# Two attentions of narrow heads: first scores given out by a table of counts, with none around the turning of the tops, which comes one and three steps later

## The chip, the cores and the metric

One core of a Trainium2 chip runs the whole program. Its engines are PE (TensorE: matrix products and, by a product with the identity, transposes), DVE (VectorE), ACT (ScalarE), POOL (GpSimd) and SP (SyncE, which issues DMAs here). Each runs its own instructions in the order in which they are written and waits on semaphores for the others. The metric is the time of one execution on the device, in microseconds (us).

## What is computed

The program is eight layers in a row on 2048 tokens of width 128 (two sequences of 1024). Two of them are attentions with 16 heads of 8 numbers each. The first leaves out blocks of 64 keys by a threshold, the second is causal. Cut to what matters:

```python
# blocked ("L2"): which key blocks a query block sees, then softmax, then a second threshold
scores = jnp.einsum('bhid,bhjd->bhij', q, k) * SCALE
scores = jnp.where(full_mask, scores, -jnp.inf)
attn = jax.nn.softmax(scores, axis=-1)
...
out = jnp.einsum('bhij,bhjd->bhid', attn, v)
# causal ("L3")
att = jnp.einsum('bhqd,bhkd->bhqk', q, k) * (1.0 / np.sqrt(D))
att = jnp.where(causal[None, None], att, NEG_BIG)
att = jax.nn.softmax(att, axis=-1)
y = jnp.einsum('bhqk,bhkd->bhqd', att, v)
```

A softmax needs the largest score of each row of queries before the exponentials.

## The kernel before

Both attentions (`causal_attention`, L1539, and `blocked_attention`, L2108) treat the 32 pairs of sequence and head in eight quads of four. A quad goes through these parts.

- **First scores** (`first`): PE computes a piece of scores, queries on the partitions, for two heads at once, into one of two double banks of PSUM, and DVE takes the row maxima of it (`maxima`, L1844 causal, L2500 blocked). The pieces are called units: 24 a quad in the causal, 32 in the blocked attention.
- **Tops**: behind a quad's last unit DVE makes the largest score of each row out of them (`top`), in a chain of small operations, and splits it in three bf16 parts, `top3`. PE turns these (`turn_tops`, 16 transposes, L1688 and L2277), and the turned rows are copied into three rows of `q_stack`: half of them by DVE in one copy, half by ACT in two (`copy_rows`, L1809 and L2430). With them in `q_stack` the next product of queries and keys has the largest score already taken off.
- **Second scores** (`second`): PE computes the scores once more, now with the keys on the partitions and the top taken off, into three other banks. ACT takes the exponentials (L1802, L2424), two instructions a step.
- **Values**: PE multiplies exponentials and values (`attend`) into one bank, from which ACT copies. In the causal attention a `norm` per half quad follows (L1734), in the blocked one sums, counts, two selects (L2339) and one turning of the outputs (`turn`, L2374).

The quads overlap. A loop over the steps of quad n, 20 causal ones and 32 blocked ones (each one block of second scores), gives PE in each step: `second(n, x)`, then some first scores of a later quad, then the tops if they are due, then values and the rest. First scores run ahead: step 0 of quad n begins with unit 11 (causal) or 14 (blocked) of quad n + 1, so quad n + 1's last unit comes in step 10 or 17, and the first units of quad n + 2 follow behind it. DVE and ACT walk the same loop in the same order.

The two double banks are a ring of items: first scores, tops, norms, sums and so on each take the next bank in turn. PE may fill a bank only when its last item but one has been read (`claim`). Behind tops two readers count, DVE and ACT:

```python
                i = at_ring[item]
                if i >= 2:
                    pe.wait_ge(taken, i - 1)
                    if i - 2 in tops_at:
                        pe.wait_ge(rows_act, 2 * tops_at[i - 2] + 2)
```

ACT's two row copies stand behind its exponentials of steps `rows_at` and `rows_at + 1`:

```python
                    if n + 1 < QUADS and x in (rows_at, rows_at + 1):
                        copy_rows(n + 1, x - rows_at)
```

Before the change the units are spread evenly, and the tops are put behind the second unit of the quad after them, wherever the spread puts that (step 12 of 20, step 19 of 32). The functions stand below with their line numbers.

## Time and profile before

| what | us |
|---|---|
| median of 3 runs | 2301.79 |
| lowest and highest of them | 2299.62, 2306.74 |
| the profiled execution, its own time | 2307.08 |
| its span, first to last instruction | 2305.2 |
| blocked attention in it, first scores to last projection | 1080 to 1651 |
| causal attention in it, the same | 1788 to 2101 |

Over the span PE is busy 1764.3 us, DVE 1460.1, ACT 1054.6 and POOL 162.3. These are averages over eight layers with different limits, so a change in two of them is read from the stretches of these two. The clock that is granted to PE has a mean of 0.874 of full speed over the span.

### The profile page before, as it was taken

How to read it: one execution, taken by the hardware profiler on the slowest of the kernel's cores; microseconds unless marked ns; L12 is line 12 of the kernel's file. 1: busy time of each engine (PE TensorE's matmuls, PEld its weight loads, DVE VectorE, ACT ScalarE, POOL GpSimd, SP SyncE). 2: the span in 40 equal slices, each digit the busy share in tenths (PEclk: the TensorE clock that was granted, in tenths of full speed). 3: DMA queues.
4: the chain of work that ended last, by engine and by line, in shares of the span. 5: the costliest groups of instructions: out<-in, count | busy, mean ns of one | idle time of the engine just before them, and what ended most of it. 6: DMA issues, size and time to landing. Idle time of an engine off the chain costs nothing. (4 is left out here: it accounts for less than half of the span.)

```text
span 2305.2 us, 43260 instructions
## 1 busy us (share of the span) xinstructions
PE 1764.3 (77%) x17447; PEld 983.5 (43%) x17447; DVE 1460.1 (63%) x2776; ACT 1054.6 (46%) x1909; POOL 162.3 (7%) x143
## 2 busy tenths in 40 slices
PE   4724368998999489974588888888583688886998
PEld 2512234444444256642144444454352344434665
DVE  4477855665666567775977777760325877743666
ACT  2122225664666322232287777778320266673221
POOL 0000000111121110031000000000023000000000
PEclk8756678999999689986599999999786599996999
DMA  1000000000000000018000000000107200000001
GB/s 36 0 0 0 0 27 1 1 1 1 1 1 2 1 18 17 21 56 192 1 2 2 2 2 2 2 2 2 34 9 187 33 2 2 2 2 8 17 17 32
DMA packets 32099, 42.58 MB, mean 18 GB/s; under 512 B 3876, under 2 KB 23608, under 8 KB 31800
## 3 DMA queue, kind: packets, MB, share of 16 engines
q1 hardware_dynamic: 31928, 40.13, 7.1%
q8 instruction: 128, 2.10, 0.4%
q14 instruction: 43, 0.35, 0.1%
HBM read 26.49 MB, written 13.63 MB: 17 GB/s over the span
## 5 line engine op out<-in xcount | busy, mean ns | idle before, releaser
L2500 DVE TENSOR_REDUCE blm_tops<-psum 128x16 f32<-128x1024 f32 x256 | 306.7, 1221 | 86.8 <-PE psum L2268 83.1
L2424 ACT ACTIVATE blm_e<-psum 128x512 f32<-128x512 f32 x512 | 278.5, 596 | 44.9 <-PE psum L2299 44.3
L946 ACT ACTIVATE wide_e<-psum,wide_minus_top 128x1024 f32<-128x1024 f32 x128 | 143.5, 1121 | 135.5 <-DVE wide_minus_top L1031 135.5
L1844 DVE TENSOR_REDUCE cau_tops<-psum 128x2 f32<-128x1024 f32 (+1 forms) x192 | 175.3, 953 | 46.0 <-PE psum L1679 33.1
L1802 ACT ACTIVATE cau_e<-psum 128x512 f32<-128x512 f32 (+1 forms) x320 | 160.9, 556 | 81.1 <-PE psum L1707 47.4
L1031 DVE TENSOR_REDUCE wide_minus_top<-psum 128x1 f32<-128x1024 f32 x128 | 150.8, 1220 | 35.7 <-PE psum L848 35.7
L439 DVE SCALAR_TENSOR_TENSOR x_res<-psum,moe_comb,x_res 128x128 f32<-128x128 f32 x528 | 148.6, 344 | 38.2 <-PE psum L382 37.0
L848 PE MATMUL psum<-wide_kt,wide_qt 64*128 64x512 f32 x512 | 150.9, 667 | 24.2 <-ACT wide_e L946 13.4
L382 PEld LDWEIGHTS psum<-moe_w,moe_prod 128*128 128x128 f32 x1056 | 138.5, 191 | 62.8 <-issue 62.4
L1036 DVE COPY wide_et<-psum 128x512 f32<-128x512 f32 x128 | 88.5, 691 | 119.0 <-PE psum L866 117.4
L2294 PE MATMUL psum<-blk_q_stack,blk_k_stack 64*128 64x256 bf16 x1024 | 130.9, 278 | 37.8 <-ACT blm_e L2424 37.8
L392 PE MATMUL psum<-x_norm_t,moe_w 128*128 128x512 f32 x264 | 139.1, 609 | 9.6 <-DMA moe_w<-in_l3f_weights_dram 8.8
L2268 PE MATMUL psum<-blk_k_stack,blk_q_stack 64*128 64x512 bf16 x512 | 109.5, 425 | 44.5 <-DVE blm_tops L2500 22.4
L2309 PE MATMUL psum<-blm_e,blk_v 128*32 128x256 f32 x2048 | 139.4, 390 | 2.3 <-ACT x_norm_t L2450 1.0
L382 PE MATMUL psum<-moe_w,moe_prod 128*128 128x128 f32 x1056 | 139.3, 275 | 0.0
L394 PE MATMUL psum<-x_norm_t,moe_w 128*128 128x512 f32 x264 | 137.1, 601 | 0.0
L2299 PE MATMUL psum<-blk_mask_t,blk_hot 64*128 64x256 bf16 x1024 | 128.5, 274 | 0.0
L866 PEld LDWEIGHTS psum<-identity,wide_e 64*128 64x128 f32 x2048 | 82.0, 142 | 100.4 <-issue 99.3
L882 PE MATMUL psum<-wide_et,wide_v 128*64 128x512 f32 x512 | 123.3, 604 | 0.0
L1674 PE MATMUL psum<-rot_k_stack,rot_q_stack 64*128 64x512 bf16 (+3 forms) x384 | 72.0, 377 | 63.4 <-DVE cau_masks L1888 32.7
L414 ACT ACTIVATE moe_gated<-psum,moe_w 128x512 f32<-128x512 f32 x68 | 46.9, 690 | 137.0 <-PE psum L392 137.0
L2294 PEld LDWEIGHTS psum<-blk_q_stack,blk_k_stack 64*128 64x128 bf16 x1024 | 50.3, 94 | 131.1 <-ACT blm_e L2424 106.6
(347 smaller groups left out, 2898.7 us busy)
## 6 DMA issues: line engine op xcount, KB each, us to landing
moe_w<-in_l1f_weights_dram SPq DMA_DIRECT2D x17, 193.5 KB, 2.4
rows_blk<-prep_blk_parts SPq DMA_DIRECT2D x8, 384.0 KB, 4.4
rows_rot<-prep_rot_parts SPq DMA_DIRECT2D x8, 384.0 KB, 4.7
moe_w<-in_l3f_weights_dram SPq DMA_DIRECT2D x16, 192.0 KB, 2.3
rows_blk<-prep_blk_parts SPq DMA_DIRECT2D x8, 256.0 KB, 4.4
blk_q_stack<-rows_blk SPq DMA_DIRECT2D x8, 256.0 KB, 7.7
blk_k_stack<-rows_blk SPq DMA_DIRECT2D x8, 256.0 KB, 10.0
rows_rot<-prep_rot_parts SPq DMA_DIRECT2D x8, 256.0 KB, 4.8
```

The costliest lines, as they stand in the source:

```text
L382: mm = pe.matmul(y_ps[g % 2][:, j * P:(j + 1) * P], prod[g % 2][:, j * P:(j + 1) * P], w[k][:, 2 * P:3 * P], start=True, stop=True)
L392: pe.matmul(a_ps[g % 2], w[k][:, 0:P], x, start=True, stop=True).then_inc(a_ready, 1)
L439: op = dve.scalar_tensor_tensor(c.x[:, t, :], y_ps[g % 2][:, j * P:(j + 1) * P], comb[:, t, e:e + 1] if isinstance(e, int) else comb[:, t, ...
L848: mm = pe.matmul(score_bank(T, h, half), qt[rows, hp, t * P:(t + 1) * P], kt[rows, hp, half * BANK:(half + 1) * BANK], start=True, stop=True)
L946: act.activation(e[h][:, :, :], score_ps(T, h), ACT.Exp, bias=minus_top[:, T, h:h + 1], accum_out=l[:, T, h:h + 1]).then_inc(exp_ready, 1)
L1031: dve.tensor_reduce(minus_top[:, T, h:h + 1], score_ps(T, h), AX.XY, ALU.max, negate=True).then_inc(top_ready, 1)
L1802: act.activation(out[:, 0:width], second_ps[(unit + h) % 3][:, 0:width], ACT.Exp, scale=SCALE).then_inc(exp_done, 1)
L1844: dve.tensor_reduce(tops[:, lo // BANK, p, t, :], src[:, :, 0:hi - lo], AX.X, ALU.max).then_inc(taken, 1)
L2294: pe.matmul(second_ps[(unit + h) % 3][:, at:at + 2 * P], k_stack[rows_of(h), gp, keys], q_stack[rows_of(h), gp, q], start=True, stop=False)
L2309: mm = pe.matmul(av_ps[32 * j:32 * j + 32, h * 2 * P:(h + 1) * 2 * P], v_window(n, 2 * p + h, 4 * half + j), e[(16 * n + part) % 3][:, h, ...
L2424: act.activation(out, second_ps[(unit + h) % 3], ACT.Exp, scale=SCALE).then_inc(exp_done, 1)
L2500: dve.tensor_reduce(tops[:, 2 * p:2 * p + 2, t, lo // BLK:(lo + BANK) // BLK], src.rearrange("p h (b j) -> p h b j", j=BLK), AX.X, ALU.max ...
```

## The change

`per_step` is a list of how many units each step gives out. In the causal attention steps 3, 7, 11, 15, 16 and 18 get two, steps 12 and 13 none, the others one (before, the pairs were in steps 4, 9, 14 and 19). In the blocked attention steps 3, 25, 28 and 31 get two, steps 8, 20, 21 and 22 none, the others one (before, each one). The tops are now turned in step `rows_at`, in the causal attention 13 in place of 12, in the blocked 22 in place of 19, and ACT's two copies move with it. `near_at`, where ACT takes the exponentials of the own blocks' distances, goes from 21 to 24. The order of the items on the ring around the tops is kept, except that in the causal attention the norm of step 12 comes ahead of the tops. The tops of quad 0 stay ahead of the loops.

```diff
@@ causal_attention
     ahead = 11
+    per_step = [1, 1, 1, 2, 1, 1, 1, 2, 1, 1, 1, 2, 0, 0, 1, 2, 2, 1, 2, 1]
...
-    rows_at, norm_at, turn_at, project_at = 12, (12, 26), (8, 10, 12, 14), (9, 11, 13, 15)
+    rows_at, norm_at, turn_at, project_at = 13, (12, 26), (8, 10, 12, 14), (9, 11, 13, 15)
...
             m = (n + 1) * per_quad + ahead
-            lo, hi = x * per_quad // steps, (x + 1) * per_quad // steps
+            lo, hi = sum(per_step[:x]), sum(per_step[:x + 1])
             return [u for u in range(m + lo, m + hi) if u < QUADS * per_quad]
 
-        def top_after(u):
-
-            return (u - 1) // per_quad - 1 if u % per_quad == 1 and u > per_quad else None
-
-        def tail_of_tops(n, x):
-            return n + 2 == QUADS and x == 12
+        def tops_of_step(n, x):
+            return x == rows_at and n + 1 < QUADS
...
                     second(n, x)
                     for u in units_of_step(n, x):
                         first(u)
-                        if top_after(u) is not None:
-                            turn_tops(top_after(u))
-                    if tail_of_tops(n, x):
+                    if tops_of_step(n, x):
                         turn_tops(n + 1)
@@ blocked_attention, the same edits and
-    ahead, rows_at, near_at, quarters = 14, 19, 21, 6
+    ahead, rows_at, near_at, quarters = 14, 22, 24, 6
+    per_step = [0 if x in (8, 20, 21, 22) else 2 if x in (3, 25, 28, 31) else 1 for x in range(steps)]
```

**Around the tops, blocked.** PE's instructions of quad 2, before: first scores of step 19 (L2268, two matmuls), the tops (L2277), the second scores of step 20 (L2294 and L2299, four rows), its first scores, and values (L2309).

```order
L2268 MATMUL psum<-blk_k_stack,blk_q_stack 128x512 x2
L2277 MATMUL psum<-identity_bf,blm_top 128x128 x16
L2294 MATMUL psum<-blk_q_stack,blk_k_stack 128x256 x2
L2299 MATMUL psum<-blk_mask_t,blk_hot 128x256 x2
L2294 MATMUL psum<-blk_q_stack,blk_k_stack 128x256 x2
L2299 MATMUL psum<-blk_mask_t,blk_hot 128x256 x2
L2268 MATMUL psum<-blk_k_stack,blk_q_stack 128x512 x2
L2309 MATMUL psum<-blm_e,blk_v 32x256 x8
```

After the change (its lines are numbered 12 lower there): second scores of step 21 (L2282, L2287), a select (L2327), second scores of step 22, the tops (L2265), values (L2297).

```order
L2282 MATMUL psum<-blk_q_stack,blk_k_stack 128x256 x2
L2287 MATMUL psum<-blk_mask_t,blk_hot 128x256 x2
L2282 MATMUL psum<-blk_q_stack,blk_k_stack 128x256 x2
L2287 MATMUL psum<-blk_mask_t,blk_hot 128x256 x2
L2327 MATMUL psum<-blm_ut,x_norm_t 8x64 x64
L2282 MATMUL psum<-blk_q_stack,blk_k_stack 128x256 x2
L2287 MATMUL psum<-blk_mask_t,blk_hot 128x256 x2
L2282 MATMUL psum<-blk_q_stack,blk_k_stack 128x256 x2
L2287 MATMUL psum<-blk_mask_t,blk_hot 128x256 x2
L2265 MATMUL psum<-identity_bf,blm_top 128x128 x16
L2297 MATMUL psum<-blm_e,blk_v 32x256 x8
```

The tops moved behind the second scores of step 22, and steps 20 to 22 hold no first scores (L2256 would be theirs).

**Step 25, blocked.** PE before: second scores, first scores, the turning of the outputs (L2374).

```order
L2294 MATMUL psum<-blk_q_stack,blk_k_stack 128x256 x2
L2299 MATMUL psum<-blk_mask_t,blk_hot 128x256 x2
L2294 MATMUL psum<-blk_q_stack,blk_k_stack 128x256 x2
L2299 MATMUL psum<-blk_mask_t,blk_hot 128x256 x2
L2268 MATMUL psum<-blk_k_stack,blk_q_stack 128x512 x2
L2374 MATMUL psum<-identity,x_norm_t 128x128 x8
```

After the change there are two units of first scores, four matmuls, ahead of the turning (L2362).

```order
L2282 MATMUL psum<-blk_q_stack,blk_k_stack 128x256 x2
L2287 MATMUL psum<-blk_mask_t,blk_hot 128x256 x2
L2282 MATMUL psum<-blk_q_stack,blk_k_stack 128x256 x2
L2287 MATMUL psum<-blk_mask_t,blk_hot 128x256 x2
L2256 MATMUL psum<-blk_k_stack,blk_q_stack 128x512 x4
L2362 MATMUL psum<-identity,x_norm_t 128x128 x8
```

**Around the tops, causal.** PE before: second scores of step 12 (L1707), its first scores (L1674 with masks, L1679), the tops (L1688), values (L1725), the norm (L1734), second scores of step 13 and its first scores.

```order
L1707 MATMUL psum<-rot_q_stack,rot_k_stack 128x256 x4
L1674 MATMUL psum<-rot_k_stack,rot_q_stack 128x256 x2
L1679 MATMUL psum<-cau_masks 128x128 x4
L1688 MATMUL psum<-identity_bf,cau_top 128x128 x16
L1725 MATMUL psum<-cau_e,rot_v 32x256 x8
L1734 MATMUL psum<-identity,cau_sums 128x128 x4
L1707 MATMUL psum<-rot_q_stack,rot_k_stack 128x256 x4
L1674 MATMUL psum<-rot_k_stack,rot_q_stack 128x384 x2
L1679 MATMUL psum<-cau_masks 128x128 x4
```

After the change: second scores of step 12 (L1704), values (L1722), the norm (L1731), second scores of step 13, the tops (L1685), values, then step 14 with first scores (L1671, L1676) and values, and the second scores and first matmuls of step 15.

```order
L1704 MATMUL psum<-rot_q_stack,rot_k_stack 128x256 x4
L1722 MATMUL psum<-cau_e,rot_v 32x256 x8
L1731 MATMUL psum<-identity,cau_sums 128x128 x4
L1704 MATMUL psum<-rot_q_stack,rot_k_stack 128x256 x4
L1685 MATMUL psum<-identity_bf,cau_top 128x128 x16
L1722 MATMUL psum<-cau_e,rot_v 32x256 x4
L1704 MATMUL psum<-rot_q_stack,rot_k_stack 128x256 x4
L1671 MATMUL psum<-rot_k_stack,rot_q_stack 128x384 x2
L1676 MATMUL psum<-cau_masks 128x128 x4
L1722 MATMUL psum<-cau_e,rot_v 32x128 x4
L1704 MATMUL psum<-rot_q_stack,rot_k_stack 128x256 x4
L1671 MATMUL psum<-rot_k_stack,rot_q_stack 128x512 x2
```

The tops moved behind the norm and the second scores of step 13; between them and the first scores that use their bank again there is now a whole step with a unit of its own, where the norm stood before.

## Rows read from the trace of the kernel before

**Rows 1.** Busy time of each engine over one quad, blocked then causal.
```profile
1296.61:1358.09 61.48, 53.65 (x955) 29.53 (x954) 47.58 (x62) 47.84 (x88) 1.96 (x1) 1.00 0.01 2
1911.89:1944.34 32.45, 27.18 (x442) 14.12 (x440) 25.38 (x35) 22.83 (x44) 0.00 (x0) 1.00 0.01 2
```

**Rows 2.** PE's waits, 1170 to 1560: line, releaser, us in total, times, longest.
```profile
PE psum L2277 <- DVE blm_tops L2500: 14.6, 6, 3.6
PE psum L2268 <- ACT blk_q_stack L2430: 3.2, 4, 1.0
```

**Rows 3.** PE's waits, 1840 to 2060, same columns.
```profile
PE psum L1674 <- ACT rot_q_stack L1809: 13.8, 6, 2.3
PE psum L1688 <- DVE cau_tops L1844: 5.1, 5, 1.1
PE psum L1688 <- DVE cau_top L742: 1.3, 1, 1.3
```

**Rows 4.** PE in order of time, blocked: start, duration, idle before and releaser.
```profile
1293.02 0.38 PE L2268 MATMUL psum<-blk_k_stack,blk_q_stack 64*128 64x512 bf16 x2
1295.61 1.07 PE L2277 MATMUL psum<-identity_bf,blm_top 128*128 128x128 bf16 x16 [2.21 <-DVE blm_tops L2500]
...
1300.01 0.39 PE L2268 MATMUL psum<-blk_k_stack,blk_q_stack 64*128 64x512 bf16 x2 [1.00 <-ACT blk_q_stack L2430]
1300.53 1.97 PE L2339 MATMUL psum<-blm_ut,x_norm_t 128*8 128x64 f32 x128
...
1304.66 0.38 PE L2268 MATMUL psum<-blk_k_stack,blk_q_stack 64*128 64x512 bf16 x2
1305.52 0.28 PE L2294 MATMUL psum<-blk_q_stack,blk_k_stack 64*128 64x256 bf16 x2 [0.48 <-ACT blm_e L2424]
...
1306.27 1.07 PE L2309 MATMUL psum<-blm_e,blk_v 128*32 128x256 f32 x16
...
1308.03 1.09 PE L2374 MATMUL psum<-identity,x_norm_t 128*128 128x128 f32 x8
1309.06 0.28 PE L2294 MATMUL psum<-blk_q_stack,blk_k_stack 64*128 64x256 bf16 x2
...
1338.94 0.41 PE L2367 MATMUL psum<-blk_hot,blm_big 128*64 128x2 bf16 x8 [0.40 <-DVE blm_tops L2500]
```

**Rows 5.** DVE in order of time, blocked, behind the chain of the tops.
```profile
1294.34 2.35 DVE L2500 TENSOR_REDUCE blm_tops<-psum 128x16 f32<-128x1024 f32 x2
```

**Rows 6.** ACT in order of time, blocked: row copies and exponentials.
```profile
1296.72 1.01 ACT L2430 COPY blk_q_stack<-psum 3x1024 bf16<-3x1024 bf16 x1 [2.40 <-PE psum L2277]
1297.75 1.09 ACT L2424 ACTIVATE blm_e<-psum 128x512 f32<-128x512 f32 x2
1298.86 1.01 ACT L2430 COPY blk_q_stack<-psum 3x1024 bf16<-3x1024 bf16 x1
```

**Rows 7.** PE in order of time, causal: steps 12 to 17, then another quad.
```profile
1909.32 0.39 PE L1707 MATMUL psum<-rot_q_stack,rot_k_stack 64*128 64x256 bf16 x4
...
1910.90 1.07 PE L1688 MATMUL psum<-identity_bf,cau_top 128*128 128x128 bf16 x16 [0.97 <-DVE cau_tops L1844]
...
1912.90 0.66 PE L1734 MATMUL psum<-identity,cau_sums 128*128 128x128 f32 x4
...
1916.18 0.34 PE L1674 MATMUL psum<-rot_k_stack,rot_q_stack 64*128 64x384 bf16 x2 [2.30 <-ACT rot_q_stack L1809]
...
1921.20 0.39 PE L1707 MATMUL psum<-rot_q_stack,rot_k_stack 64*128 64x256 bf16 x4
...
1948.63 0.34 PE L1674 MATMUL psum<-rot_k_stack,rot_q_stack 64*128 64x384 bf16 x2 [2.30 <-ACT rot_q_stack L1809]
...
1954.49 0.39 PE L1707 MATMUL psum<-rot_q_stack,rot_k_stack 64*128 64x256 bf16 x4
```

**Rows 8.** DVE in order of time, causal: three maxima in a row.
```profile
1917.90 2.69 DVE L1844 TENSOR_REDUCE cau_tops<-psum 128x2 f32<-128x1024 f32 x3 [0.27 <-PE psum L1679]
```

**Rows 9.** Four us of the causal attention: engines, granted clock, DMA.
```profile
1948.00:1952.00 4.00, 3.37 (x34) 1.29 (x34) 1.83 (x2) 1.57 (x3) 0.00 (x0) 0.66 0.02 4
```

More of the change, by code:

```diff
@@ L1636, in positions @@
                         where["first", u], count = count, count + 1
-                        if top_after(u) is not None:
-                            where["tops", top_after(u)], count = count, count + 1
-                    if tail_of_tops(n, x):
+                        if u == per_quad + 1:
+                            where["tops", 0], count = count, count + 1
+                    if n >= 0 and tops_of_step(n, x):
                         where["tops", n + 1], count = count, count + 1
@@ L1764, in _ @@
                 first(u)
-                if top_after(u) is not None:
-                    turn_tops(top_after(u))
+                if u == per_quad + 1:
+                    turn_tops(0)
             for n in range(QUADS):
@@ L1771, in _ @@
                         first(u)
-                        if top_after(u) is not None:
-                            turn_tops(top_after(u))
-                    if tail_of_tops(n, x):
+                    if tops_of_step(n, x):
                         turn_tops(n + 1)
@@ L1892, in _ @@
                 maxima(u)
-                if top_after(u) is not None:
-                    copy_rows(top_after(u))
+                if u == per_quad + 1:
+                    copy_rows(0)
             for n in range(QUADS):
@@ L1898, in _ @@
                         maxima(u)
-                        if top_after(u) is not None:
-                            copy_rows(top_after(u))
-                    if tail_of_tops(n, x):
+                    if tops_of_step(n, x):
                         copy_rows(n + 1)
@@ L2178, in units_of_step, with tops_of_step @@
             m = (n + 1) * per_quad + ahead
-            lo, hi = x * per_quad // steps, (x + 1) * per_quad // steps
+            lo, hi = sum(per_step[:x]), sum(per_step[:x + 1])
             return [u for u in range(m + lo, m + hi) if u < QUADS * per_quad]
-        def top_after(u):
-            return (u - 1) // per_quad - 1 if u % per_quad == 1 and u > per_quad else None
-        def tail_of_tops(n, x):
-            return n + 2 == QUADS and x == rows_at
+        def tops_of_step(n, x):
+            return x == rows_at and n + 1 < QUADS
         def ring_of_step(n, x):
@@ L2225, in positions @@
                 ring.append(("first", u))
-                if top_after(u) is not None:
-                    ring.append(("tops", top_after(u)))
+                if u == per_quad + 1:
+                    ring.append(("tops", 0))
             for n in range(QUADS):
@@ L2231, in positions @@
                         ring.append(("first", u))
-                        if top_after(u) is not None:
-                            ring.append(("tops", top_after(u)))
-                    if tail_of_tops(n, x):
+                    if tops_of_step(n, x):
                         ring.append(("tops", n + 1))
@@ L2391, in _ @@
                 first(u)
-                if top_after(u) is not None:
-                    turn_tops(top_after(u))
+                if u == per_quad + 1:
+                    turn_tops(0)
             for n in range(QUADS):
@@ L2398, in _ @@
                         first(u)
-                        if top_after(u) is not None:
-                            turn_tops(top_after(u))
-                    if tail_of_tops(n, x):
+                    if tops_of_step(n, x):
                         turn_tops(n + 1)
@@ L2606, in _ @@
                 maxima(u)
-                if top_after(u) is not None:
-                    copy_rows(top_after(u))
+                if u == per_quad + 1:
+                    copy_rows(0)
             for n in range(QUADS):
@@ L2612, in _ @@
                         maxima(u)
-                        if top_after(u) is not None:
-                            copy_rows(top_after(u))
-                    if tail_of_tops(n, x):
+                    if tops_of_step(n, x):
                         copy_rows(n + 1)
```

## The prediction

> **What bounds the kernel now.** The program is a row of stages, one after the other, on one core. The change touches two: the block-sparse attention (about 1080 to 1651 us of the profiled execution) and the causal one (about 1788 to 2101). First I read the busy time of the engines over one whole quad of each [rows 1]: 61.48 us, of which PE is busy 53.65, DVE 47.58, ACT 47.84; and 32.45 us, PE 27.18, DVE 25.38, ACT 22.83. The clock is 1.00 there. PE is the fullest, no engine is full: what counts is who waits for whom. So next I read PE's waits [rows 2, 3]. The reader is to see that two of them belong to the turning of the tops: the transposes wait for DVE (14.6 us in six quads; 5.1 and 1.3), and later first scores wait for ACT's copy of the turned rows (3.2; 13.8). Last I read one quad of each in order of time [rows 4 to 8].
>
> In the blocked quad, first scores of step 19 start at 1293.02 and the tops at 1295.61, 2.21 us idle, because DVE ends the chain of small operations on the last maximum only at 1294.34 and must then take one more maximum, at 1.2 us [rows 4, 5]. ACT has nothing in its hands meanwhile, 2.40 us [rows 6]. Then the first scores of step 21 stand 1.00 us behind ACT's second row copy. In the causal quad the waits are 0.97 and 2.30 us [rows 7].
>
> **The change, part by part.** No instruction is added or taken away; per quad 24 and 32 first scores remain, the order within the ring of two PSUM buffers remains, and so do ACT's two copies at 1.01 us each [rows 6]. No DMA and no queue of SP or POOL is touched. The cost is only in when things stand in line.
>
> Blocked, steps 20 to 25, worked from rows. Step 20 now follows step 19 with no tops between: 0.86 us from a first score to the next step (1304.66 to 1305.52), so at 1293.9. Second and first scores take 0.75 together (1305.52 to 1306.27), second alone 0.45, values 1.0. Step 20: 1293.9 to 1295.3. Step 21: second scores to 1295.8; the select (1.97) wants the bank that ACT empties behind its two exponentials, so 1296.3 to 1298.2. Step 22: second to 1298.6, tops to 1299.6, values to 1300.6. The tops wait for nothing: their rows were ready near 1294.3 and DVE's two maxima ended by 1296.7. So the 2.21 is gone; steps 20 to 22 cover it. If they did not, it would cost at most that again.
> What is late next is ACT. It starts the first copy at 1299.9, then empties the values bank (0.5), then the exponentials of step 23 (1.1, from about 1301.5), then the second copy, to 1303.6. The first scores of step 24 want both copies: 1303.7, a wait of 1.1 in place of 1.00. Step 25 starts at 1305.0, step 26 before the change at 1309.06. In step 25 two first scores stand ahead of the turning of the outputs, which wants the buffer of the first of them: its maximum runs 1305.9 to 1307.2, the turning takes 1.0, step 26 starts 1308.2. Ahead by 0.86 us, where 3.2 was taken away. Steps 28 and 31, two first scores each, and step 3 with two eat another 0.5; step 8 without any gives 0.3 back, and the 0.40 wait of the counts for a maximum (step 10, [rows 4]) goes, since DVE has one less ahead of it. Sum: 0.86 - 0.55 + 0.3 + 0.4 = **1.0 us a quad**.
>
> Causal, steps 12 to 17. Before, step 12 starts 1909.32 and step 17 1921.20 [rows 7]. Now step 11 has two first scores (0.3 of work and 0.2 of wait for a maximum), so step 12 starts 1909.85; values 1.0 and norm 0.6 [rows 7] follow, and step 13 starts 1911.7. Tops 1911.9 to 1912.9, no wait. ACT: exponentials of 13, copy to 1914.25, exponentials of 14 to 1915.35, copy to 1916.4. PE does step 14 meanwhile, waits 0.5 for the exponentials in step 15 (1914.9), and its first score waits until 1916.5: 1.35 where 2.30 stood. Now four first scores come in two steps; their maxima take 2.69 for three [rows 8], and the ones of step 16 wait 0.2 and 0.95. Step 17 starts 1920.25: 0.95 ahead, and from there both orders have the same left. Steps 0 to 11 come out within 0.2. So **1.0 us a quad**.
>
> Sum: blocked, six quads with first scores behind the tops: 1.0 each, 0.5 more in quad 0 whose wait is 3.6 [rows 2], 0.5 less in quad 5 where DVE also takes the output rows, 0.2 in quad 6: 6.2. Causal: six at 1.0, and quad 6, whose 1.3 wait [rows 3] has nothing behind it, 1.0: 7.0. The clock: after the 2.30 wait that ends at 1916.18 it stays at 1.00, that is 2.4 GHz [rows 1]; after the same wait at 1948.63 it is 0.66 over four us, so part of it at 1.2 GHz [rows 9], and from there to step 17 takes 5.86 us in place of 5.02 [rows 7]. Such a stretch stands behind four of the six causal waits and three of the blocked; in the blocked ones a wait for the copy goes in exchange, so 0.4 net each. At stake 4 x 0.85 + 3 x 0.4 = 4.6; with the idle time cut into pieces of about 1 us I take a third, 1.6. Together 14.8, so 2307.1 (span 2305.2 and 1.9 around it) becomes 2292.3. The profiled execution lies 5.3 above the median of the three runs, 2301.8, and I forecast against the median: **2287 us**.
>
> Bounds per quad: nothing given back but the waits (0); or all of 3.2 and 3.27 kept, 6 x 3.2 + 1.4 + 0.2 = 20.8 in the one and 6 x 3.27 + 1.3 - 0.7 (quad 4 waits only 0.2) = 20.2 in the other, with the clock 45.6 in all.
>
> A rule that speaks against the change: the PE waits for the copy repeat in every quad and the buffer they wait for is one of two, and PE stands 2.30 us though DVE and ACT both have idle time in that quad [rows 1, 7]. The Trainium skill, Perfetto Trace Analysis, section Identifying Performance Opportunities, says that the same gap repeating can mean too few buffers in PSUM; then re-timing moves the gaps and the time stays near 2302. The trace agrees for the wait on the copy, which my count keeps at 1.1 and 1.35, not for the wait on DVE's chain, which is no buffer's.
>
> **The rivals.** (a) The waits only move: two buffers hold, the pairs give all of it back. For it: DVE has 14 us free of 61 and 7 of 32 [rows 1], and in the nine steps 23 to 31 it must take 12 maxima (14 us at 1.2) in some 14.5 us. Against: the count above. Time 2302, and within 0.3% (6.9 us, about what a measurement of this kernel can tell) it is "same". (b) Slower: the pairs of first scores. If PE stands a whole maximum (1.2 us) behind each of the blocked pairs at 3, 25, 28 and 31, that is 4.9 against 3.2, 1.7 lost in each of six quads, 2302 + 10 = 2312, causal even. It decides from 0.8 us a pair on; I count 1.0, 0.3, 0 and 0.3. Against it: DVE is not full. (c) The gains stay: if ACT reaches its second copy sooner than I count, so that the exponentials don't stand ahead of it, half of the bound of 45 comes, 2302 - 23 = 2279, with the clock 2276.
>
> **How the numbers follow.** Forecast (2279 to 2295) 0.56; (a) 0.20; (b) 0.06; (c) 0.18. Faster by over 0.3% is the forecast and (c), 0.74; same is (a), 0.20; slower is (b), 0.06. The range leaves out (b), half of (c) beyond 2275, and little of (a): 2274 to 2302.
>
> **What the profile after would show.** Right: no wait of the tops for DVE in quads 0 to 6 of either attention; the wait of first scores for ACT's copy about 1 us per blocked quad and 1.3 per causal, in step 24 and 15; the waits of first scores and of the turning for maxima up by 1 to 1.5 us a quad; DVE's waits for first scores little changed; quads of 60.5 and 31.5 us at full clock in place of 61.5 and 32.5. Wrong: if the turning of step 25 doesn't wait, the gain is nearer 2 us a quad; if a step behind 25 starts later than before the change, it is (b); if the clock falls in steps 20 to 22, where PE has no first scores, the blocked part loses a part of a us each time.

## The result, and the profile after

| | us |
|---|---|
| before, median of 6 runs (lowest, highest) | 2303.15 (2294.62, 2306.74) |
| after, median of 6 runs (lowest, highest) | 2288.78 (2280.92, 2293.15) |
| ratio, 95% interval | 0.9939, 0.9915 to 0.9963 |
| profiled execution after, its span | 2286.98, 2285.1 |

The change makes the kernel 0.6% faster: 14.4 us between the medians, where 14.8 were forecast. The two profiled executions lie 20.1 us apart (spans 2305.2 and 2285.1), and not all of this is the change's: the blocked attention's first second scores start at 1137.88 us before and at 1132.30 after, so 5.6 us are gone in code that is the same in both.

First the busy time of the engines after, by stretches: from the end of the tops in blocked quad 2 to the end of the tops in the next quad, the same in causal quad 2, then the whole of blocked quad 0 and of causal quad 4 from their step 0. Columns: length; PE, PEld (PE's loading of weights), DVE, ACT, POOL with the number of instructions; granted clock; DMA share; GB/s.

```profile
1288.36:1349.24 60.88, 54.00 (x955) 29.50 (x954) 47.43 (x61) 47.62 (x89) 1.96 (x1) 1.00 0.01 2
1893.40:1925.07 31.67, 27.34 (x442) 14.06 (x441) 25.30 (x35) 22.78 (x45) 0.00 (x0) 1.00 0.01 2
1132.30:1184.67 52.37, 43.16 (x563) 20.29 (x559) 43.17 (x47) 44.01 (x81) 0.00 (x0) 0.95 0.01 2
1937.05:1982.26 45.21, 40.55 (x486) 22.44 (x482) 27.94 (x40) 22.88 (x45) 0.00 (x0) 0.85 0.01 1
```

Against [rows 1] the engines have the same work; the quad is 0.60 us shorter in the blocked attention and 0.78 in the causal one. PE's idle time fell by 0.95 and 0.94, and its recorded busy time for the same instructions rose by 0.35 and 0.16. Next PE's waits after, over the blocked attention (1160 to 1530, first three rows) and the causal one (1822 to 2036, next three), and last a row of the kernel before that [rows 3] leaves out (same window as there): line, releaser, us in total, times, longest.

```profile
PE psum L2282 <- ACT blm_e L2410: 27.0, 61, 0.7
PE psum L2256 <- ACT blk_q_stack L2416: 6.0, 6, 1.0
PE psum L2362 <- DVE blm_tops L2486: 5.5, 5, 1.1
...
PE psum L1704 <- ACT cau_e L1797: 10.0, 25, 0.6
PE psum L1671 <- ACT rot_q_stack L1804: 7.3, 6, 1.2
PE psum L1671 <- DVE cau_tops L1839: 5.4, 11, 0.8
...
PE psum L1674 <- DVE cau_tops L1844: 2.6, 8, 0.4
```

The transposes' wait for DVE, 14.6 us in [rows 2] and 5.1 and 1.3 in [rows 3], has no row any more. The wait for ACT's copies went from 3.2 to 6.0 in the blocked attention (1.0 a quad, now in all six) and from 13.8 to 7.3 in the causal one. New is the turning's wait for maxima (1.1 in each of five quads). The wait of first scores for maxima in the causal attention grew from 2.6 to 5.4. The largest wait of all, for ACT's exponentials, grew too: over the whole stages from 37.8 to 40.9 in the blocked and from 11.2 to 15.6 in the causal attention.

Then the same quads in order of time, PE: start, duration, line, idle before and releaser. First the start of step 17 before (L2294), then blocked quad 2 after (steps 17, 21, 22, 24, 25, 26), then causal quad 2 after (the tops of step 13, first scores of steps 15 and 16).

```profile
1288.12 0.28 PE L2294 MATMUL psum<-blk_q_stack,blk_k_stack 64*128 64x256 bf16 x2
...
1276.70 0.28 PE L2282 MATMUL psum<-blk_q_stack,blk_k_stack 64*128 64x256 bf16 x2
...
1284.78 2.11 PE L2327 MATMUL psum<-blm_ut,x_norm_t 128*8 128x64 f32 x128 [0.16 <-ACT blm_ut L2430]
...
1287.37 1.07 PE L2265 MATMUL psum<-identity_bf,blm_top 128*128 128x128 bf16 x16
...
1292.36 0.39 PE L2256 MATMUL psum<-blk_k_stack,blk_q_stack 64*128 64x512 bf16 x2 [1.00 <-ACT blk_q_stack L2416]
...
1295.84 1.09 PE L2362 MATMUL psum<-identity,x_norm_t 128*128 128x128 f32 x8 [1.11 <-DVE blm_tops L2486]
...
1296.86 0.28 PE L2282 MATMUL psum<-blk_q_stack,blk_k_stack 64*128 64x256 bf16 x2
...
1892.40 1.07 PE L1685 MATMUL psum<-identity_bf,cau_top 128*128 128x128 bf16 x16
...
1896.91 0.39 PE L1671 MATMUL psum<-rot_k_stack,rot_q_stack 64*128 64x512 bf16 x2 [1.21 <-ACT rot_q_stack L1804]
...
1898.73 0.23 PE L1671 MATMUL psum<-rot_k_stack,rot_q_stack 64*128 64x128 bf16 x2 [0.21 <-DVE cau_tops L1839]
...
1899.87 0.39 PE L1671 MATMUL psum<-rot_k_stack,rot_q_stack 64*128 64x512 bf16 x2 [0.79 <-DVE cau_tops L1839]
```

The order of events is the forecast one: the tops wait for nothing, the copy is waited for in step 24 (1.00) and, causal, in step 15 (1.21), the turning of step 25 behind its pair of first scores (1.11), the causal pairs 0.21 and 0.79. Step 26 is what to compare with [rows 4]: it starts 20.16 us behind step 17 after (1296.86 - 1276.70) and 20.94 before (step 17 at 1288.12), so 0.78 ahead.

The starts of the second scores of each step give the lead of the kernel after at every step of blocked quad 2:

| step | 20 | 22 | 24 | 25 | 26 | 30 | next 4 | next 9 | next 11 | next 17 |
|---|---|---|---|---|---|---|---|---|---|---|
| lead, us | 2.73 | 4.19 | 3.34 | 2.17 | 0.78 | 0.37 | -0.15 | 0.07 | 0.46 | 0.46 |

By step 22 the lead is 4.2 us, but part of it is work put off: the tops (1.07) and two units of first scores (0.38 each) are done by then in the kernel before and still to come in the kernel after, so that by these rows I estimate some 2.4 us of waits taken away. By step 4 of the next quad the whole lead is given back, and 0.46 comes again behind that. Quads 1 and 3 lose and regain the same from step 26 on, but stand 1.0 and 1.2 us further ahead there: step 22 of the kernel before takes 2.64 and 2.88 us in them and 1.78 in quad 2, with stalls of PE for which the profile shows no cause (see below).

### The profile page after: what moved, and what is told of

It reads as the page before. It is cut to its first block and busy times, and to the rows that moved or that the text cites. A ratio compares the mean times of both kernels' runs of the same rounds, so it can differ in the third digit from the quotient of the medians.

```text
span 2285.1 us, 43260 instructions
## 1 busy us (share of the span) xinstructions
PE 1752.8 (77%) x17447; PEld 975.2 (43%) x17447; DVE 1458.9 (64%) x2776; ACT 1051.7 (46%) x1909; POOL 162.4 (7%) x143
## 5 line engine op out<-in xcount | busy, mean ns | idle before, releaser
L2282 PE MATMUL psum<-blk_q_stack,blk_k_stack 64*128 64x256 bf16 x1024 | 129.2, 276 | 40.9 <-ACT blm_e L2410 40.9
L2256 PE MATMUL psum<-blk_k_stack,blk_q_stack 64*128 64x512 bf16 x512 | 105.4, 421 | 48.9 <-DVE blm_tops L2486 23.1
L2297 PE MATMUL psum<-blm_e,blk_v 128*32 128x256 f32 x2048 | 137.1, 385 | 1.7 <-ACT blm_ut L2430 0.9
L2287 PE MATMUL psum<-blk_mask_t,blk_hot 64*128 64x256 bf16 x1024 | 126.8, 271 | 0.0
L1671 PE MATMUL psum<-rot_k_stack,rot_q_stack 64*128 64x512 bf16 (+3 forms) x384 | 69.1, 368 | 61.9 <-DVE cau_masks L1883 32.8
L2282 PEld LDWEIGHTS psum<-blk_q_stack,blk_k_stack 64*128 64x128 bf16 x1024 | 49.9, 93 | 135.3 <-ACT blm_e L2410 111.4
```

What stands on the lines that cost most here:

```text
L2282: pe.matmul(second_ps[(unit + h) % 3][:, at:at + 2 * P], k_stack[rows_of(h), gp, keys], q_stack[rows_of(h), gp, q], start=True, stop=False)
```

## Experiments

All are read by stages: from the first second scores of quad 0 to those of the last step of quad 7, and by the distance from step 0 of a quad to step 0 of the next. "Old" and "new" are the code of before and after. Each ratio is against runs of the kernel before that were taken beside it on the same chip; e1 to e4, e5 to e8, e9 and e10 to e12 ran on four different chips.

| kernel | median (runs) | ratio, 95% | blocked stage | its quads 0, 2 | causal stage | its quads 2, 4 |
|---|---|---|---|---|---|---|
| before | 2303.15 (6) | | 482.8 | 56.6, 61.49 | 261.5 | 32.44, 41.45 |
| after | 2288.78 (6) | 0.9939, 0.9915 to 0.9963 | 472.2 | 52.4, 61.02 | 257.9 | 31.69, 45.21 |
| e1 blocked new, causal old | 2294.67 (7) | 0.9967, 0.9953 to 0.9981 | 473.1 | 52.4, 60.88 | 264.5 | 32.44, 45.19 |
| e12 blocked old, causal new | 2298.98 (10) | 0.9972, 0.9957 to 0.9986 | 484.9 | 58.6, 61.46 | 259.4 | 31.67, 48.15 |
| e2 even, tops late | 2282.14 (4) | 0.9910, 0.9891 to 0.9930 | 474.3 | 55.5, 60.80 | 248.3 | 30.75, 41.72 |
| e3 uneven, tops early | 2305.28 (10) | 1.0007, 0.9989 to 1.0025 | 492.7 | 56.2, 63.17 | 254.0 | 31.68, 41.09 |
| e4 after, rows by DVE | 2283.23 (4) | 0.9924, 0.9899 to 0.9950 | 464.9 | 51.7, 60.04 | 254.8 | 31.17, 44.75 |
| e5 e2, rows by DVE | 2276.09 (4) | 0.9891, 0.9873 to 0.9909 | 472.2 | 58.1, 60.09 | 250.4 | 30.48, 42.67 |
| e6 e5, quad 0 uneven | 2273.29 (5) | 0.9891, 0.9873 to 0.9910 | 466.3 | 52.4, 60.12 | 247.5 | 30.47, 40.97 |
| e7 e2, blocked tops in step 20 | 2285.57 (1) | | 481.0 | 58.9, 62.25 | 247.8 | 30.76, 41.27 |
| e8 after, pair at 26 | 2282.77 (1) | | 468.8 | 53.1, 60.12 | 256.4 | 31.68, 45.15 |
| e9 blocked pair at 26, causal even, rows by DVE | 2271.87 (4) | 0.9871, 0.9847 to 0.9895 | 462.9 | 52.1, 59.44 | 248.9 | 31.86, 41.22 |
| e10 after, again | 2291.11 (1) | | 477.7 | 53.3, 62.30 | 257.9 | 31.68, 48.00 |
| e11 before, again | 2301.83 (1) | | 483.5 | 58.3, 61.46 | 263.7 | 33.27, 43.78 |

Four of the steady quads in the table ran at a lower clock than the others: blocked quad 2 of e7 (62.25) and of e10 (62.30) at 0.97, causal quad 2 of e9 (31.86) and of e11 (33.27) at 0.95. Every other quad 2 of the table ran at 1.00. Quads 1 and 3 at 1.00 took 60.88 and 61.04 us in e10 and 30.47 us each in e9.

**e1: the blocked half alone.** The causal attention is that of before.

```diff
 blocked_attention
-    ahead, rows_at, near_at, quarters = 14, 19, 21, 6
+    ahead, rows_at, near_at, quarters = 14, 22, 24, 6
+    per_step = [0 if x in (8, 20, 21, 22) else 2 if x in (3, 25, 28, 31) else 1 for x in range(steps)]
... (the other edits of the change in this function)
```

> The blocked attention changed, the causal one as before. Theory (the two gains add, each made in its own stage): the blocked stage, first second scores to last step, gains the 10.6 us that the profile after shows, the causal one 0; time 2303 - 10.6 = 2292.5. Rival (the causal stage gains most, and the blocked stage's gain in the profile is the luck of one execution): about 2299.

8.8 us by the medians (2303.5 for the kernel before in this company; by the interval 4.4 to 10.8), 9.6 by the stage. By the stage the blocked half brings more than the 6.6 that the forecast has for it with its share of the clock. Against expectation, the old causal code took 45.19 us in quad 4 here and 41.45 in the profile before.

**e2: the tops late, first scores evenly spread.** This leaves of the change only the place of the tops.

```diff
-    per_step = [1, 1, 1, 2, 1, 1, 1, 2, 1, 1, 1, 2, 0, 0, 1, 2, 2, 1, 2, 1]
+    per_step = [(x + 1) * per_quad // steps - x * per_quad // steps for x in range(steps)]
...
-    per_step = [0 if x in (8, 20, 21, 22) else 2 if x in (3, 25, 28, 31) else 1 for x in range(steps)]
+    per_step = [(x + 1) * per_quad // steps - x * per_quad // steps for x in range(steps)]
```

> The tops come as late as in the change, but first scores are spread evenly as before, so some stand between the quad's last unit and the tops. Theory (the empty steps are what counts, since the bank that the first scores of step 20 want is read by DVE only behind the chain): the wait of 2.2 us moves from the tops to the first scores of blocked step 20, the wait for the copy stays at 1.0; blocked stage as before within 2 us, causal within 3; time 2300 to 2304. Rival (the later place of the tops alone does it): no wait over 1.2 us around the tops, time 2289 as with the whole change.

The theory that the empty steps are needed fell, and the time is below what the rival had, too. e2 is better than the whole change by the medians (the intervals of the two ratios overlap a little); by the stages the blocked attention is as with the whole change (474.3, and 472.2, 477.7 and 473.1 in after, e10 and e1) and the causal one some 10 us shorter. PE in order of time, quad 0 of the blocked attention, then quad 2, then causal quad 2:

```profile
1166.12 0.41 PE L2256 MATMUL psum<-blk_k_stack,blk_q_stack 64*128 64x512 bf16 x2 [2.49 <-DVE blm_tops L2486]
...
1287.57 0.39 PE L2256 MATMUL psum<-blk_k_stack,blk_q_stack 64*128 64x512 bf16 x2 [1.11 <-DVE blm_tops L2486]
...
1292.33 1.07 PE L2265 MATMUL psum<-identity_bf,blm_top 128*128 128x128 bf16 x16
...
1897.52 0.39 PE L1671 MATMUL psum<-rot_k_stack,rot_q_stack 64*128 64x512 bf16 x2 [2.10 <-ACT rot_q_stack L1804]
```

The chain on DVE is now waited for by the first scores of step 20, 1.11 instead of the tops' 2.21 in [rows 4], since PE has more to do before it needs DVE; no pair has to be paid for afterwards. In the causal attention the copy costs 2.10, nearly as before, yet the quad is 0.9 us shorter than with the uneven list. Only in blocked quad 0, where no select stands between the steps and PE comes to step 20 sooner, is the wait 2.49, and the quad 3.1 us longer than after.

**e3: first scores uneven, the tops where they were.** The other part alone.

```diff
-    rows_at, norm_at, turn_at, project_at = 13, (12, 26), (8, 10, 12, 14), (9, 11, 13, 15)
+    rows_at, norm_at, turn_at, project_at = 12, (12, 26), (8, 10, 12, 14), (9, 11, 13, 15)
-    ahead, rows_at, near_at, quarters = 14, 22, 24, 6
+    ahead, rows_at, near_at, quarters = 14, 19, 21, 6
```

> First scores given out unevenly as in the change, but the tops where they stood before (steps 12 and 19), right ahead of the empty steps. Theory (both parts are needed): the tops wait 2.2 us (blocked) and 1.0 (causal) for DVE as before, the wait for ACT's copy goes, since two steps without first scores lie behind it, and the pairs give back 1 us or more; blocked stage 0 to 3 us less than before, causal 0 to 6; time 2295 to 2302. Rival (the empty steps alone do it, wherever the tops are): 2289.

No gain in the total, which is the sum of two opposite results. In the blocked attention a steady quad loses 1.7 us, more than expected, and the stage 9.9 (a part of it by the clock, 0.97 in quads 1, 3, 4 and 5). In the causal attention a steady quad gains 0.76, as with the whole change, and the stage 7.5. PE in order of time, blocked quad 2, then the tops of causal quad 2:

```profile
1286.80 1.07 PE L2265 MATMUL psum<-identity_bf,blm_top 128*128 128x128 bf16 x16 [2.21 <-DVE blm_tops L2486]
...
1291.71 1.97 PE L2327 MATMUL psum<-blm_ut,x_norm_t 128*8 128x64 f32 x128 [1.51 <-ACT blm_ut L2430]
...
1300.60 1.09 PE L2362 MATMUL psum<-identity,x_norm_t 128*128 128x128 f32 x8 [1.11 <-DVE blm_tops L2486]
...
1907.90 1.07 PE L1685 MATMUL psum<-identity_bf,cau_top 128*128 128x128 bf16 x16
```

In the blocked attention the 2.21 stays. Where the first scores of step 21 waited 1.00 for ACT's copy, the select waits 1.51 for ACT, which stands in those same copies before it empties the values bank. So the empty steps win nothing there, and the pair of step 25 still costs the turning 1.11. In the causal attention the tops of step 12 no longer wait for DVE (0.97 in [rows 7]), and step 12 has no first scores ahead of them there; the empty steps alone bring as much a quad as the whole change.

**e4: after, with all turned rows copied by DVE.** One more copy on DVE in place of ACT's two.

```diff
             def copy_rows(n):
                 src = serve("tops", n)
+                dve.tensor_copy(q_stack[top_rows(1), 2 * n:2 * n + 2, :],
+                                src[top_rows(1), :, :].bitcast(BF16)).then_inc(rows_act, 2)
...
-                    if n + 1 < QUADS and x in (rows_at, rows_at + 1):
-                        copy_rows(n + 1, x - rows_at)
```

> The changed kernel, with the rows that ACT copies copied by DVE in one instruction beside its own. Theory (behind the tops ACT's copies are what first scores wait for, 7.5 and 7.3 us in the two stages after the change): these waits go, the exponentials behind them come 2 us sooner a quad, and DVE takes its 1.2 us where it had been idle for PE; 8 us below the changed kernel, 2281. Rival (DVE is what holds the steps behind the tops, with its pairs of maxima): 14 copies at 1.2 us come on top, and the time is 2289 to 2300.

ACT's copies are indeed next: the quads are 1.0 and 0.5 us shorter. In the total this is less than the 8 us expected (5.6 by the medians), and the intervals of the two ratios overlap. The wait for the copies in the blocked attention, 7.5 in the expectation, is 6.0 in the rows above. PE in order of time, blocked (first row) and causal quad 2: the turning's wait falls to 0.74, and where the copy was waited for 1.21 it is 0.66.

```profile
1296.19 1.09 PE L2360 MATMUL psum<-identity,x_norm_t 128*128 128x128 f32 x8 [0.74 <-DVE blm_tops L2480]
...
1893.03 0.39 PE L1671 MATMUL psum<-rot_k_stack,rot_q_stack 64*128 64x512 bf16 x2 [0.66 <-DVE rot_q_stack L1847]
```

**e5 and e6: e2 with DVE's copies, and then with the uneven list in blocked quad 0 alone.**

```diff
+    uneven = [0 if x in (8, 20, 21, 22) else 2 if x in (3, 25, 28, 31) else 1 for x in range(steps)]
...
-            lo, hi = sum(per_step[:x]), sum(per_step[:x + 1])
+            given_out = per_step if n else uneven
+            lo, hi = sum(given_out[:x]), sum(given_out[:x + 1])
```

> Tops late, first scores even, and DVE copies all turned rows. Theory (with even first scores the one wait left behind the tops is ACT's copies, 6.0 and 10.5 us of waits; each attention keeps what it gained by DVE's copy in the changed kernel or more): blocked quads 59.8 in place of 60.8, causal 29.8 to 30.2 in place of 30.75, time 2282 - 11 = 2271. Rival (the gain of DVE's copy came from the uneven order, whose pairs ACT's late copy made worse): quads as in the even one, 2282.

> The same, with the uneven table in quad 0 of the blocked attention alone. Theory (in quad 0, which has no sums and selects of a quad before it between its steps, DVE is the full engine right behind the tops, and the empty steps let the chain pass; in the later quads the table takes as much as it gives): quad 0 at 51.7 to 52.4 in place of 55.5, the others unchanged, 3 us less than the last kernel, 2268. Rival (quad 0 gains only through the clock, which fell in the even order and stayed up in the uneven one): quad 0 within 1 us.

e5's steady quads (60.1 and 30.5) came out 0.3 above the expectation, its quad 0 at 58.1. e6 takes 52.4 there, 5.7 less. The whole of the two quads, e5 and then e6:

```profile
1132.71:1190.79 58.08, 47.90 (x563) 21.74 (x560) 45.97 (x49) 42.19 (x79) 0.00 (x0) 0.84 0.01 1
```

```profile
1133.60:1185.97 52.37, 44.88 (x562) 20.75 (x559) 44.33 (x48) 41.91 (x79) 0.00 (x0) 0.91 0.01 2
```

PE's idle time is 2.7 us less (10.18 and 7.49), its busy time 3.0 less at a higher clock (0.84 and 0.91). So waits make up half, and the rival, the clock, the other half in these two executions. By the medians the list is worth 2.8, and the ratios are the same, so the timed runs don't settle the size. The totals, 2276 and 2273, lie 5 us above the expected 2271 and 2268.

**e7: e2 with the blocked tops one step later than before the change, not three.**

```diff
-    ahead, rows_at, near_at, quarters = 14, 22, 24, 6
+    ahead, rows_at, near_at, quarters = 14, 20, 22, 6
```

> Even first scores, blocked tops one step later than before (step 20) in place of three, causal 13. Theory (the chain takes 4.1 us behind the maximum of step 17 and each first score behind it waits in turn, so the PE's wait is only shared out, about 1 us at step 20's first scores and 1 at the tops): blocked quads 60.9 to 61.3, between 60.8 (tops at 22) and 61.5 (19). Rival (one step is enough): 60.8 or less. Rival (it takes three): 61.5.

Quads 1 and 2 took 62.2 us, 0.8 more than before the change, where no theory had over 61.5; quad 4 took 60.68. PE in order of time, quad 2 and then quad 4, and below them the whole of the two quads and the two us behind the waits in quad 2:

```profile
1291.51 0.39 PE L2256 MATMUL psum<-blk_k_stack,blk_q_stack 64*128 64x512 bf16 x2 [1.13 <-DVE blm_tops L2486]
1292.64 1.89 PE L2265 MATMUL psum<-identity_bf,blm_top 128*128 128x128 bf16 x16 [0.74 <-DVE blm_tops L2486]
...
1416.64 1.07 PE L2265 MATMUL psum<-identity_bf,blm_top 128*128 128x128 bf16 x16 [0.74 <-DVE blm_tops L2486]
```

```profile
1252.75:1315.00 62.25, 55.18 (x953) 30.37 (x954) 47.49 (x62) 47.64 (x89) 1.96 (x1) 0.97 0.01 2
1376.77:1437.45 60.68, 53.80 (x953) 29.50 (x954) 47.48 (x62) 47.73 (x89) 1.96 (x1) 1.00 0.01 2
1293.00:1295.00 2.00, 2.00 (x23) 1.57 (x24) 1.15 (x2) 0.44 (x1) 0.00 (x0) 0.50 0.00 0
```

The first scores of step 20 wait for the chain, and the tops right behind them wait again, for the maximum that comes after the chain. In quad 2 the clock then falls to 0.50, that is 1.2 GHz, and the transposes take 1.89 instead of 1.07; in quad 4 the first scores wait 0.79 instead of 1.13, the tops 0.74 again, and the clock stays up. PE's idle time is nearly the same (7.07 and 6.88, and 7.08 in e2), so the loss of quad 2 is the clock's and not the waits'. Where the clock stays up, one step is enough, as the rival had it (quad 3, 61.77, has a stall of 1.14 without a cause in it). Whether this place of the tops brings the clock down more often than e2's is open: there is one profile of it.

**e8: after, with the pair of step 25 in step 26.**

```diff
-    per_step = [0 if x in (8, 20, 21, 22) else 2 if x in (3, 25, 28, 31) else 1 for x in range(steps)]
+    per_step = [0 if x in (8, 20, 21, 22) else 2 if x in (3, 26, 28, 31) else 1 for x in range(steps)]
```

> The changed kernel with the blocked pair of first scores of step 25 moved to step 26, away from the turning of the outputs. Theory (the turning waits 1.1 us a quad for the maximum of the pair's first): that wait goes, step 26 starts as far ahead as step 25 (2.2 us against the kernel before in place of 0.8) and some comes back in steps 26 to 28, blocked quads 60.0 to 60.5 in place of 60.9. Rival (DVE is behind anyway and the wait goes to the next first score): 60.9.

The steady quads are 60.1 as expected. Of PE's waits over the blocked attention the turning's row (5.5 us after) is gone, the copy's stands:

```profile
PE psum L2256 <- ACT blk_q_stack L2416: 6.0, 6, 1.0
PE psum L2256 <- DVE blm_tops L2486: 1.6, 4, 0.4
```

**e9: what helped, together.** e4 with the pair at step 26 and the causal list even; the two diffs stand above.

> What the runs so far point to: blocked attention with the uneven table and its pair at 26 in place of 25, causal with even first scores, tops late in both, all rows copied by DVE. Theory (the terms add: DVE's copy is worth 1.0 a blocked quad on the uneven order, the pair at 26 another 0.8, causal as in the even order with DVE's copy): blocked quads 59.0 to 59.4, quad 0 51.7 to 52.4, causal 30.5; 5 us less than even with DVE's copy and the table in quad 0 alone, which had blocked quads of 60.1, so a ratio near 0.987 to the kernel before. Rival (with DVE making the copies, the pair at 26 finds DVE behind and gives the 0.8 back): blocked quads 59.8 to 60.1, ratio 0.989.

The lowest ratio of all, 0.9871; its interval ends below that of the change, but overlaps those of e5 and e6. Quads came out as the theory had them: 59.0 to 59.4 blocked, 52.1 in quad 0, 30.5 causal but for quad 2. PE's waits, blocked, without the exponentials' row; no row for a copy is left:

```profile
PE psum L2254 <- DVE blm_tops L2480: 1.7, 5, 0.4
PE psum L2366 <- DVE blm_tops L2480: 1.2, 2, 0.7
PE psum L2325 <- ACT blm_ut L2428: 0.8, 5, 0.2
PE psum L2360 <- DVE blm_tops L2480: 0.8, 4, 0.2
```

**e10, e11, e12: after and before profiled once more, and the causal half alone** (before, with the causal attention of after), because causal quad 4 was unexplained.

> The changed kernel, unchanged, profiled in another execution. Open is why quad 4 of the causal attention took 45.2 us in its first profile against 41.5 before. If the clock around the output projections is chance of an execution, quad 4 lies anywhere between 41 and 45 and need not agree with the first. If it belongs to the uneven causal order (three profiles with it and the late tops gave 44.8 to 45.2, five with the even order 41.0 to 42.7), it is 44.5 to 45.5 again, and quad 7 about 24.7 again. The other causal quads 31.7, the blocked quads 60.9, except where the engine stalls for nothing shown.

> The kernel before, unchanged, profiled in another execution. If its quad 4 of 41.45 us in the causal attention was chance, it may be up to 45.2 here, as it was with the same causal code in the kernel that has only the blocked half of the change. If the stalls of PE in quads 1, 3 and 4 of its blocked attention (0.9 to 1.1 us each, with nothing shown that it waits for) were chance, these quads take 61.5 here as quad 2 did; if they belong to the order of its instructions, 62.3 to 62.6 again. Blocked stage 479 to 483 us, causal 261 to 265.

> The causal half of the change alone, with the blocked attention of before. By my account the causal stage loses about 0.75 us in each quiet quad and 1.6 where a fall of the clock behind the 2.30 us wait goes, 4 to 8 us in all before the projections of quad 4, and the blocked stage stays at 479 to 483: time 4 to 8 below that of before, ratio 0.9965 to 0.9985. If the uneven causal order always loses the clock in quads 4 and 7 (3.8 and 1.5 us), the ratio is 0.998 or more and quad 4 is 45 us; if the loss is chance, quad 4 may be 41.5 and the stage near 253.

The halves add up: e12 brings 5.6 us by the medians, e1 8.8, together 14.4, the whole change 14.4. That is closer than their intervals (3.2 to 9.9 and 4.4 to 10.8) could promise. The quad 4 of e10 and e12, 48.0 and 48.1, is above what any of the expectations allowed, and quad 7 took 23.2 in both, so that its 24.7 after was chance. Quad 4 as a whole, in the kernels before, e11, after e10 and e12, by one row each of the stretch from its step 0 to the next (after stands above):

```profile
1958.60:2000.05 41.45, 36.42 (x485) 20.73 (x482) 28.05 (x40) 22.93 (x44) 0.00 (x0) 0.96 0.01 2
```

```profile
1950.79:1994.57 43.78, 39.31 (x485) 22.57 (x482) 28.17 (x40) 22.87 (x44) 0.00 (x0) 0.88 0.01 1
```

```profile
1939.96:1987.96 48.00, 43.49 (x484) 24.05 (x480) 27.92 (x40) 22.87 (x45) 0.00 (x0) 0.79 0.01 1
```

```profile
1951.90:2000.05 48.15, 43.50 (x486) 24.21 (x482) 27.94 (x40) 22.88 (x45) 0.00 (x0) 0.79 0.01 1
```

PE's idle time hardly differs (5.03, 4.47, 4.51, 4.65); its busy time does, and the clock with it: 0.96 and 0.88 against 0.79. Old code took 41.45, 43.78 and 45.19 us (before, e11, e1), the new causal order 45.21, 48.00 and 48.15 (after, e10, e12). So this quad varies by up to 3.7 us with one causal code, and by 2.3 and 2.8 between two executions of one program. The new order is 3.7 us slower here on the mean of three, but the two ranges touch, so this size is not shown. What is clear is the split by list: all five profiles with the new causal order lie at 44.75 or above (e4, e8 too), all five of the even order with late tops at 42.67 or below, and on the two chips that ran both they keep apart. The list with early tops (e3) took 41.09. How the order pulls the clock down is open.

## Why the prediction was right, and which of its terms were not

**The total.** 14.8 forecast, 14.4 measured, and part of that fit is luck. The forecast has 6.6 for the blocked half (6.2 and a third of the clock's 1.2) and 8.1 for the causal one (7.0 and a third of 3.4). The medians of e1 and e12, 8.8 and 5.6, have intervals that hold these numbers. The stages tell more, as means of three profiles each with old and new code: blocked before, e11, e12 483.7, and after, e10, e1 474.3, a gain of 9.4; causal before, e11, e1 263.2, and after, e10, e12 258.4, a gain of 4.9. By these the blocked half was forecast too low, the causal one too high, and the errors cancelled. (A third of the 4.6 at stake for the clock is 1.5, not 1.6.)

**Blocked, the steady quad.** The mechanism was right link by link. Step 25 was to start 2.28 ahead (1305.0, before 1307.28) and was 2.17; step 26 0.86 and was 0.78. The failing term is the pairs of steps 28, 31 and 3: 0.55 counted, 0.93 lost (0.78 to -0.15), of it 0.41, 0.31 and 0.20 in turn. Step 8 gave 0.22 for 0.3, the counts 0.39 for 0.4. So 0.46 in quad 2 for the 1.0 forecast. e8 shows that the pair at 25, counted at 1.0, was placed badly: one step later it frees 0.8 us a quad.

**Blocked, the rest.** Quad 0 won 5.2 us on the mean (57.84 to 52.67) where 1.5 was written down for it. That price was for the wait of 3.6 in [rows 2], and as far as waits go it was near: PE's idle time in this quad fell by 1.8 us (10.97 before, by the row below, and 9.21 after). The larger part is busy time for the same instructions, at a clock of 0.89 before and 0.95 after; the failing term is the clock, for which I took 0.4 us in all, for the three blocked quads where it falls. The profiles show that in the blocked attention it is here that the empty steps pay, on top of late tops: 7.5 to 9.2 us of PE's time are idle with them (after, e1, e4, e6, e8, e9, e10) and 10.2 to 12.1 without (e2, e5, e7).

```profile
1137.88:1194.51 56.63, 45.66 (x562) 21.13 (x559) 45.09 (x48) 44.09 (x81) 0.00 (x0) 0.89 0.01 1
```

Quads 1 to 4 won 3.5 together on the means for the 4.0 forecast (0.65 in quad 4), and quad 5 won 1.3 for 0.5. But part of both is stalls of PE for which the profile shows no cause ("issue": nothing is shown that PE waits for). Quads 3 and 5 in the kernel before (first two rows, PE in order of time) and in e11:

```profile
1365.47 0.39 PE L2268 MATMUL psum<-blk_k_stack,blk_q_stack 64*128 64x512 bf16 x2 [0.94 <-issue]
...
1490.74 0.28 PE L2339 MATMUL psum<-blm_ut,x_norm_t 128*8 128x64 f32 x3 [1.58 <-issue]
```

```profile
1356.17 0.39 PE L2268 MATMUL psum<-blk_k_stack,blk_q_stack 64*128 64x512 bf16 x2 [0.93 <-issue]
1480.64 0.28 PE L2339 MATMUL psum<-blm_ut,x_norm_t 128*8 128x64 f32 x3 [1.36 <-issue]
```

They come at the same instruction in both executions, and again in e12, the third profile of the old blocked code (1.48 and 1.32), with a smaller one in quad 1 of each (0.46, 0.39, 0.39). The three profiles of the new code have 0.80 (two, elsewhere), 0 and 0.34. On the means that is 3.0 us in the old code and 0.4 in the new: some 2.5 us of the blocked gain, and no step of the prediction has it.

**Causal.** Without quad 4 the means give 8.5, where the forecast has 7.1 (8.1 less the 1.0 of quad 4): 1.33, 1.63, 1.04, 1.03, 1.67 and 1.81 in quads 0 to 3, 5 and 6 (quad 7 even). That holds the clock, too. Where no fall stood behind the wait before, the gain was 0.75 (quad 2, 32.44 to 31.69): step 17 was 0.89 ahead for the 0.95 forecast, with the pairs of step 16 waiting 0.21 and 0.79 for 0.2 and 0.95, and steps 17 to 11 took another 0.12. Where a fall stood (quads 1 and 5, 0.95 before, 1.00 after), the gain was 1.63 and 1.67: nearly all of the 0.85 came back there, not a third of it. The failing step is "six at 1.0": quad 4 is one of the six and lost 3.65 on the means, at a lower clock. The profile before showed that it is the odd one (its tops wait only 0.2, and the output projections stand in it), and I counted it like the others.

**The rivals.** (a), that the waits only move, did not come. It is what the list does in the steady blocked quads: e2 without it takes 60.8, after 60.9 to 61.0. (b) did not come: the turning waits 1.1, and the later pairs cost 0.3 a piece, under the 0.8 from which it decides. It did come in the blocked half of e3, where nothing had been won ahead of the pairs. (c) did not come, since ACT's second copy is waited for about as counted; its time is reached only in kernels that take the copies off ACT (2276.09 in e5, 2271.87 in e9).

**What the gain comes from.** The prediction gave it to the empty steps ("steps 20 to 22 cover it"). In the blocked attention e2 and e3 show that it is the later place of the tops: it alone wins 0.7 us a steady quad, the list alone loses 1.7, and on top of late tops the list is worth nothing but in quad 0. In the causal attention either part alone wins: the list 0.76 a steady quad, late tops 1.69, and both together no more than the list's 0.76. So there, too, the list takes back 0.9 of what late tops give, and more in quad 4.

The gap behind the row copies repeats in every quad with a ring of two banks, for which the Trainium skill, Perfetto Trace Analysis, section Identifying Performance Opportunities, offers too little PSUM as a reason. The runs agree only in part: e9 has the same two banks and no such wait left in the blocked attention, because another engine empties them sooner; in the causal one 1.42 us of it stay (e9's and e5's longest).

```profile
1891.99 0.39 PE L1671 MATMUL psum<-rot_k_stack,rot_q_stack 64*128 64x512 bf16 x2 [1.42 <-DVE rot_q_stack L1847]
```

## What to carry to other kernels

When a consumer waits for a chain on another engine, move the consumer first and try it alone: work pushed out of its way must be done later and comes back as new waits (4.2 us ahead at step 22, 0.46 left). Place what is pushed back by what stands behind it, step by step; one step decided 0.8 us a quad (e8). Before a longer quad is put down to an order of instructions, compare its idle time and its clock: e7's quad 2 took 1.6 us more than its quad 4 with nearly the same idle time, by the clock. And price the odd quads (the first, and those with other work in them) by themselves: here they held the larger errors.

## What was not expected of the hardware

- PE stalls of 0.9 to 1.6 us for which no wait is shown recurred at the same instruction in all three profiles of the old blocked code (before, e11, e12), and are smaller, elsewhere or absent in the new code (0.31 and 0.49 after, 0.34 in e1, none in e10). They are worth some 2.5 us of the stage; their cause is open.
- The same code took 41.45, 43.78 and 45.19 us in three profiles (old causal quad 4), with the granted clock at 0.96, 0.88 and 0.85. A single pair of profiles, one old and one new, could have put the change's effect on this quad anywhere from 0 to 6.7 us.
- In one execution the clock fell behind the waits of one quad and not behind much the same waits of another (e7, quads 2 and 4: 0.97 and 1.00 over the quad, 62.25 and 60.68 us, idle 7.07 and 6.88).
